# Plain 4-byte attention projections, full-height second expert product and one-product biases in a four-phase transformer kernel

## The chip, the cores and the metric

The kernel runs on one core of one Trainium2 chip. The metric is the device time of one execution in microseconds. The kernel before takes 1519.26 us in the median of 3 runs (1517.28 to 1524.6).

## The reference

The input is x of shape 16 x 512 x 128 (16 sequences of 512 tokens, model width 128), all float32. Four residual blocks follow one another; each first takes a layer norm of x over its last axis.

```python
x = x + attn_a(layernorm(x))      # 8 heads of 16, softmax(QK^T/4)V, then @ Wo + bo
x = x + ffn(layernorm(x))         # 8 experts, top 2 by softmax(xn @ gate^T), weights renormalised
x = x + attn_b(layernorm(x))      # 64 heads of 2: causal linear attention with cumulative sums
x = x + ffn(layernorm(x))         # the same experts again

# attn_a: Q, K, V = xn @ Wq + bq, xn @ Wk + bk, xn @ Wv + bv
# ffn, for each expert e: h = xn @ w1[e] (128 -> 2*176); g, u = split(h)
#                         y = (silu(g) * u) @ w2[e]      (176 -> 128)
# attn_b: q, k = softmax over the 2 entries of a head, v; out = cumulative sums; out @ Wo^T + bo
```

## The kernel before

x stays on chip (`x_all`) all the time. Four phases run one after another, with a barrier of all engines between them: attention (0 to about 690 us of the profiled execution), experts `f1` (to about 920), linear attention (to about 1255), experts `f2` (to the end). Inside a phase each engine has its own hand-written list of instructions, and semaphores tie the lists together. Nothing is reordered by a planner: what stands behind a waiting instruction on an engine waits too.

**Attention.** Sequences are pipelined. Body `b` has 32 items (8 heads x 4 chunks of 128 tokens). For each item TensorE computes the scores of sequence `b` (`score`, L782) and those of sequence `b+1` that only serve to find the row maxima (`largest`, L759). Both use 64 rows of the array (three stacked 16-row pieces plus the maximum), on opposite halves. After each four items four products with the values follow (`weigh`, L794), each 32 columns wide, side by side. VectorE reduces the maxima (L1002), ScalarE takes exponentials (L917). Other work is put in at fixed items: `project` for sequence `b+2` at items 10, 13, 16 and 19 (norm transposes, Q, K, V), `turn_back` and `project_out` for `b-1` at items 11 and 15, router logits of `b-2` at item 0.

Products of exact float32 size are done in this phase as three products of float32r halves (`three_products`, L76 to L81): each operand is split in a high part (a rounding copy on ScalarE) and a low part (a subtraction on VectorE, `vector_lo`, `out_lo`, `Route.vector_lo`). The weights are split in `setup` in the same way. Elsewhere (expert and linear phase) operands are plain float32, and one product in the source gives two records of matmul and weight load in the trace. A transpose, and a product of float32r, gives one.

**Experts.** The router wrote each token row, once per chosen expert, into `sorted_rows` in HBM. 71 tiles of 256 rows follow (`TILES`), each with one expert. Step `s` of TensorE does `turn(s)` (two transposes, L1262), `hidden(s-1)` (two products for the first 128 of 176 hidden units, L1272, and one of 112 columns for the other 48, L1276), `turn_back(s-3)` (two transposes, L1292) and `output(s-2)` (L1283 over 128 rows, L1285 over the remaining 48 rows, into the same bank). Sync issues for each tile the rows (132 KB, L1221) and the expert's weights (312 KB, L1229); the weights of tile `i` wait until `output(i-4)` is done, and the rows of tile `i+1` are issued behind them. GpSimd writes each tile back with two indirect DMAs (L1381). ScalarE copies and takes silu, VectorE multiplies.

**Linear attention.** 16 sequences are pipelined over bodies `t`. TensorE: `project(t+1, 1)`, `turn_norm(t+2)`, router ranks, `accumulate` (cumulative sums as products with triangular masks, L1490), `project(t+2, 0)`, `turn_rows`, router logits (L326), `turn_o(t)`, `project_out(t)`. `project` makes two chunks of 256 columns in one bank, each with a plain product (L1473) and a float32r product that adds the bias (L1474): `ones` of 64 rows, `bias` of 64 rows of which two hold the high and the low half. `project_out` does the same for four chunks of 128 columns (L1508, L1509). VectorE's order ends each body with `add_out` (L1667) and the router's statistics. GpSimd does the inverse square roots of both norms and, for earlier sequences, eight indirect DMAs (L563) in each body.

Of the kernel before, what the change touches and what calls it, by code (L numbers as in the profile page):

```python
# [75 lines left out]
def three_products(tensor, out, stationary, moving, start=True, stop=True):  # L76

    (s_hi, s_lo), (m_hi, m_lo) = stationary, moving
    tensor.matmul(out, s_hi, m_hi, start=start, stop=False)
    tensor.matmul(out, s_hi, m_lo, start=False, stop=False)  # L80
    return tensor.matmul(out, s_lo, m_hi, start=False, stop=stop)  # L81


def halves(w):

    return w[0][:, :], w[1][:, :]


# [13 lines left out]
class Norm:  # L102


    def __init__(self, nc, space, sem, x_all, ident, transposed, in_time_order=False,
                 scalar_rows=False, plain=False):
        self.in_time_order = in_time_order
# [10 lines left out]
        if scalar_rows:  # L118
            self.scaled_mean = space.sb("ln_scaled_mean", [P, CH])
            self.shift = space.sb("ln_shift", [P, CH])  # L120
            self.zero = space.sb("ln_zero", [P, CH])
            self.scaled_done = sem(f"{space.tag}_ln_scaled_done")
            self.shift_done = sem(f"{space.tag}_ln_shift_done")
        t = space.tag
        if plain:
            self.turned = [space.sb(f"xn{i}", [P, SEQ]) for i in range(2)]
            self.copied = sem(f"{t}_xn_copied")
        else:
            self.hi = [space.sb(f"xn_hi{i}", [P, SEQ], F32R) for i in range(2)]
            self.lo = [space.sb(f"xn_lo{i}", [P, SEQ], F32R) for i in range(2)]  # L130
            self.hi_done, self.lo_done = sem(f"{t}_xn_hi_done"), sem(f"{t}_xn_lo_done")
        self.plain = plain
# [7 lines left out]

    def halves(self, b_parity):
        return self.hi[b_parity][:, :], self.lo[b_parity][:, :]

    def halves_chunk(self, b_parity, c):
        return (self.hi[b_parity][:, c * P:(c + 1) * P], self.lo[b_parity][:, c * P:(c + 1) * P])
# [46 lines left out]
    def vector_rows(self, dve, b, chunks=range(CH)):  # L192
        if 0 in chunks:
            dve.wait_ge(self.rstd_done, b + 1)
        for c in chunks:
            last = dve.tensor_scalar(self.rows[:, c, :], self.x_all[:, b, c, :], self.moments[:, c, 0:1],
                                     self.rstd[:, c:c + 1], ALU.subtract, ALU.mult)
        if c == CH - 1:
            last.then_inc(self.rows_done, 1)

    def tensor_transposes(self, pe, b):
        pe.wait_ge(self.rows_done, b + 1)
        at_least(pe, self.copied if self.plain else self.lo_done, b)
# [10 lines left out]
    def scalar_hi(self, act, b, parity):  # L214
        act.wait_ge(self.transposes_done, b + 1)
        act.copy(self.columns(self.hi[parity]), self.read_turned()).then_inc(self.hi_done, 1)

    def vector_lo(self, dve, b, parity):
        dve.wait_ge(self.hi_done, b + 1)
        dve.tensor_tensor(self.columns(self.lo[parity]), self.read_turned(),  # L220
                          self.columns(self.hi[parity]).bitcast(F32), ALU.subtract).then_inc(self.lo_done, 1)

    def read_turned(self):
        t = self.transposed[:, :]
        return t.rearrange("d (c p) -> d c p", c=CH) if self.in_time_order else t

    def columns(self, half):

        return half[:, :].rearrange("d (p c) -> d c p", c=CH) if self.in_time_order else half[:, :]


class Route:
# [6 lines left out]
    def __init__(self, nc, space, sem, x_all, ident, gate, dispatch, layer, turned, small, plain=False):  # L239
# [10 lines left out]
        if plain:  # L250
            self.token_columns, self.columns_done = sb("r_columns", [P, SEQ]), sem(f"{tag}_r_columns_done")
        else:
            self.hi, self.lo = sb("r_hi", [P, SEQ], F32R), sb("r_lo", [P, SEQ], F32R)
            self.hi_done, self.lo_done = sem(f"{tag}_r_hi_done"), sem(f"{tag}_r_lo_done")
        self.plain = plain
# [64 lines left out]
    def tensor_logits(self, pe, b):  # L320
        pe.wait_ge(self.columns_done if self.plain else self.lo_done, b + 1)
        at_least(pe, self.logits_copied, b)
        for c in range(CH):
            t = slice(c * P, (c + 1) * P)
            if self.plain:
                last = pe.matmul(self.small_ps[:, c * EXPERTS:(c + 1) * EXPERTS], self.token_columns[:, t],  # L326
                                 self.gate[:, :], start=True, stop=True)
                continue
            gate_hi, gate_lo = self.gate
# [245 lines left out]
def attention_phase(nc, sem, x_all, ident, wq, wk, wv, wo, a, stacks, x_loaded, gate, dispatch, tag):  # L575
# [27 lines left out]
    with ExitStack() as ctx:  # L603
# [129 lines left out]
        def _(pe):  # L733
            def project(b, q, part):
# [9 lines left out]
                if part == 2:  # L744
                    pe.wait_ge(q_lo_done, b + 1)
                    three_products(pe, work_ps[:, :], halves(wk), norm.halves(q)).then_inc(k_proj, 1)
# [1308 lines left out]
```

## Time and profile before

| what | value |
|---|---|
| median of 3 runs | 1519.26 us |
| the profiled execution, its own time | 1528.34 us |
| its span (first to last instruction) | 1526.6 us |
| TensorE busy | 1266.2 us, 83% |
| VectorE busy | 887.1 us, 58% |
| ScalarE busy | 771.0 us, 51% |
| GpSimd busy | 716.8 us, 47% |
| mean granted TensorE clock | 0.881 of full |

The shares are averages over four phases with different limits, so each phase has to be read by itself. Matmul records overlap: the end of one is modelled, and includes the way through the array. How fast TensorE works is therefore read from the distance between starts, not from the length of a record. "PEld" is the loading of the stationary operand, which can run beside the product before it.

### The profile page before, as it was taken

The page shows a single profiled execution, that of the slowest core. Times are in us where ns is not written, and L with a number is a line of the kernel's source. Part 1 is how long each engine was busy: PE and PEld are TensorE (multiplying, and loading weights), DVE is VectorE, ACT ScalarE, POOL GpSimd, SP SyncE. Part 2 cuts the span into 40 slices and gives each one's busy share as a digit, 9 for nine tenths or more (in the row PEclk, how much of TensorE's full clock was granted, in tenths as well). Part 3 has the DMA queues.
Part 4 walks back from the last instruction along what each step waited for, and adds up shares of the span by engine and source line. Part 5 has one row for each costly group of instructions (what it writes and reads, how often), then busy time and mean ns, then how long its engine had stood idle before and what let it go on. Part 6 is the DMA issues. An engine that isn't in the chain of part 4 may idle for free. (4 is left out here: it accounts for less than half of the span.)

```text
span 1526.6 us, 23343 instructions
## 1 busy us (share of the span) xinstructions
PE 1266.2 (83%) x6232; PEld 727.9 (48%) x6232; DVE 887.1 (58%) x2538; ACT 771.0 (51%) x1717; POOL 716.8 (47%) x912
## 2 busy tenths in 40 slices
PE   1899999989898898936999994999999509999950
PEld 1434444444444443324666662666666406666630
DVE  2778878787878886241333334788887613333322
ACT  2277767667776665513555542355554204555520
POOL 3211151515252533242666663237665654666664
PEclk9999989888999998557999995999999659999985
DMA  5334262323232322005667753011110126776648
GB/s 154 51 59 110 54 132 53 73 44 72 46 70 52 73 60 41 13 27 158 196 200 197 199 154 114 28 53 60 50 35 31 42 86 187 197 196 199 197 145 269
DMA packets 106322, 159.55 MB, mean 105 GB/s; under 512 B 23557, under 2 KB 54938, under 8 KB 106192
## 3 DMA queue, kind: packets, MB, share of 16 engines
q1 hardware_dynamic: 88912, 123.93, 32.7%
q0 software_dynamic: 17280, 34.13, 6.7%
q8 instruction: 52, 0.85, 0.2%
q14 instruction: 78, 0.64, 0.2%
HBM read 91.05 MB, written 47.26 MB: 91 GB/s over the span
## 5 line engine op out<-in xcount | busy, mean ns | idle before, releaser
L1002 DVE TENSOR_REDUCE a_neg_max<-a_max 128x1 f32<-128x512 f32 x512 | 339.9, 682 | 100.9 <-PE a_max L759 97.4
L917 ACT ACTIVATE a_probs<-a_score 128x512 f32<-128x512 f32 x512 | 296.2, 597 | 138.0 <-PE a_score L782 136.3
L1381 POOL DMA_INDIRECT token_rows<-f_y_rows,f_rows x284 | 279.1, 983 | 179.6 <-issue 130.4
L782 PE MATMUL a_score<-q_stack,k_stack 64*128 64x512 f32 x512 | 238.9, 520 | 19.5 <-ACT a_probs L917 19.0
L1342 DVE TENSOR_TENSOR f_act<-f_silu,f_main 128x256 f32<-128x256 f32 x142 | 59.8, 421 | 315.2 <-ACT f_silu L1315 315.2
L759 PE MATMUL a_max<-k_stack,q_stack 64*128 64x512 f32 x512 | 237.1, 521 | 4.1 <-DMA k_stack<-a_k_lo 3.1
L782 PEld LDWEIGHTS a_score<-q_stack,k_stack 64*128 64x128 f32 x512 | 95.5, 209 | 178.4 <-ACT a_probs L917 125.3
L794 PE MATMUL a_pv<-a_probs,a_v_ones 128*32 128x512 f32 x1024 | 165.1, 718 | 0.2
L563 POOL DMA_INDIRECT sorted_rows<-a_r_rows,a_r_places x128 | 124.0, 969 | 65.6 <-issue 35.2
L1272 PE MATMUL f_main<-f_x_turned,f_weights 128*128 128x256 f32 x568 | 149.3, 386 | 0.0
L563 POOL DMA_INDIRECT sorted_rows<-b_r_rows,b_r_places x128 | 127.8, 998 | 45.2 <-issue 36.2
L1326 ACT COPY f_y_columns<-f_y 128x256 f32<-128x256 f32 x142 | 52.8, 372 | 128.5 <-PE f_y L1285 128.5
L1262 PE MATMUL f_turned<-ident,f_rows 128*128 128x128 f32 x284 | 63.6, 307 | 62.5 <-DMA f_rows<-sorted_rows 62.5
L1272 PEld LDWEIGHTS f_main<-f_x_turned,f_weights 128*128 128x128 f32 x568 | 98.8, 194 | 8.4 <-issue 0.7
L759 PEld LDWEIGHTS a_max<-k_stack,q_stack 64*128 64x128 f32 x512 | 95.7, 208 | 14.0 <-DVE a_neg_max L1002 8.4
L1285 PE MATMUL f_y<-f_rest_act,f_weights 48*128 48x256 f32 x284 | 98.8, 428 | 0.0
L1315 ACT ACTIVATE f_silu<-f_main 128x256 f32<-128x256 f32 x142 | 54.4, 383 | 70.7 <-PE f_main L1272 70.6
L1310 ACT COPY f_x_turned<-f_turned 128x256 f32<-128x256 f32 x142 | 52.8, 372 | 73.4 <-PE f_turned L1262 73.3
L1276 PE MATMUL f_rest<-f_x_turned,f_weights 128*112 128x256 f32 x284 | 85.8, 384 | 0.0
L1283 PE MATMUL f_y<-f_act,f_weights 128*128 128x256 f32 x284 | 84.8, 380 | 0.0
L546 POOL TENSOR_TENSOR a_r_shifted<-a_r_moments,a_r_eps 128x4 f32<-128x4 f32 x16 | 3.2, 199 | 173.4 <-DVE a_r_moments L407 173.4
L1262 PEld LDWEIGHTS f_turned<-ident,f_rows 128*128 128x128 f32 x284 | 29.5, 144 | 109.3 <-DMA f_rows<-sorted_rows 65.9
(312 smaller groups left out, 2347.4 us busy)
## 6 DMA issues: line engine op xcount, KB each, us to landing
f_weights<-packs SPq DMA_DIRECT2D x142, 312.0 KB, 3.2
f_rows<-sorted_rows SPq DMA_DIRECT2D x142, 132.0 KB, 3.0
q_stack<-a_q_hi SPq DMA_DIRECT2D x64, 128.0 KB
k_stack<-a_k_hi SPq DMA_DIRECT2D x64, 128.0 KB
b_pair<-token_rows SPq DMA_DIRECT2D x32, 256.0 KB, 3.0
f_pair<-token_rows SPq DMA_DIRECT2D x32, 256.0 KB, 4.2
token_rows<-f_y_rows,f_rows POOLq DMA_INDIRECT x284, 3.1
x_all<-in_x SPq DMA_DIRECT2D x16, 256.0 KB, 5.2
```

The costliest lines, as they stand in the source:

```text
L563: pool.indirect_dma_start(out=self.dispatch.sorted_rows[:, :], out_offset=bass.IndirectOffsetOnAxis(ap=self.places[k][i][:, c:c + 1], axis=0),
L759: pe.matmul(max_ps[j % 3][:, :], stacked_head(q_stack, q, h)[:, c * P:(c + 1) * P], stacked_head(k_stack, q, h), start=True, stop=True).th ...
L782: pe.matmul(score_ps[i % 2][:, :], stacked_head(k_stack, q, h)[:, c * P:(c + 1) * P], stacked_head(q_stack, q, h), start=True, stop=True). ...
L794: pe.matmul(pv_ps[32 * side:32 * side + 32, :], v_ones[q][:, c, h, :], probs[i % (2 * BURST)][:, :], start=(c == 0), stop=(c == CH - 1)).t ...
L917: act.activation(probs[i % (2 * BURST)][:, :], score_ps[i % 2][:, :], ACT.Exp, scale=HEAD ** -0.5)\
L1002: dve.tensor_reduce(neg_max[:, h, c:c + 1], max_ps[j % 3][:, :], AX.X, ALU.max, negate=True)\
L1262: last = pe.transpose(turned_ps[i % 2][:, c * P:(c + 1) * P], rows[i % ROW_BUFFERS][:, c, 0:D], ident[:, :])
L1272: last = pe.matmul(main_ps[i % 2][:, half, :], w[:, half * MAIN:(half + 1) * MAIN], x, start=True, stop=True)
L1276: pe.matmul(rest_ps[0:BLOCK3, :], w[:, 2 * MAIN:AT_DOWN], x, start=True, stop=True)\
L1283: pe.matmul(y_ps[:, :], w[:, AT_DOWN:AT_DOWN + D], act_f[i % 2][:, :], start=True, stop=False)
L1285: pe.matmul(y_ps[:, :], w[0:REST, AT_DOWN + D:PACK], rest_f[i % 2][0:REST, :], start=False, stop=True)\
L1381: pool.indirect_dma_start(out=dispatch.token_rows[:, :], out_offset=bass.IndirectOffsetOnAxis(ap=rows[n][:, c, AT_ID:AT_ID + 1].bitcast(U3 ...
```

## The change

Three edits, and the removal of what they make unused.

1. In the attention phase all `three_products` become one plain float32 product. The high and low halves of the normed rows, of the attention output and of the router's rows are replaced by one copy on ScalarE; the subtractions on VectorE go. The weights are used as they are loaded.
2. In the expert phase the product with the last 48 hidden units runs over all 128 rows. The rows above 48 of `rest_f` are set to zero once, at the start of the phase; the weights have finite fill there.
3. In the linear phase the bias is written first, by one float32r product of 512 columns over a whole bank (`start=True`), and the plain products add to it. `ones`, `bias` and `bias_out` have 128 rows where they had 64.

```diff
 # attention, TensorE
                 if part == 1:
-                    pe.wait_ge(norm.lo_done, b + 1)
-                    three_products(pe, work_ps[:, :], halves(wq), norm.halves(q)).then_inc(q_proj, 1)
+                    pe.wait_ge(norm.copied, b + 1)
+                    pe.matmul(work_ps[:, :], wq[:, :], norm.turned[q][:, :], start=True, stop=True).then_inc(q_proj, 1)
...
                     for c in range(CH):
-                        last = three_products(pe, work_ps[:, c * P:(c + 1) * P], norm.halves_chunk(q, c), halves(wv))
+                        t = slice(c * P, (c + 1) * P)
+                        last = pe.matmul(work_ps[:, t], norm.turned[q][:, t], wv[:, :], start=True, stop=True)
...
-                pe.wait_ge(o_lo_done, b + 1)
+                pe.wait_ge(o_copied, b + 1)
                 for c in range(CH):
                     t = slice(c * P, (c + 1) * P)
-                    last = three_products(pe, out_ps[:, c, :], (o_hi[:, t], o_lo[:, t]), halves(wo))
+                    last = pe.matmul(out_ps[:, c, :], o_columns[:, t], wo[:, :], start=True, stop=True)
 # attention, VectorE
-                if part == 3:
-                    norm.vector_lo(dve, b, q)
...
-                        if i == AT_BACK + 1:
-                            out_lo(b - 1)
...
-                        if i == AT_ROUTE_LO:
-                            route.vector_lo(dve, b - 1)
 # experts
-                pe.matmul(y_ps[:, :], w[0:REST, AT_DOWN + D:PACK], rest_f[i % 2][0:REST, :], start=False, stop=True)\
+                pe.matmul(y_ps[:, :], w[:, AT_DOWN + D:PACK], rest_f[i % 2][:, :], start=False, stop=True)\
...
+            for i in range(2):
+                last = dve.memset(rest_f[i][:, :], 0.0)
+            last.then_inc(rest_cleared, 1)
+            dve.wait_ge(rest_cleared, 1)
 # linear
+                pe.matmul(proj_ps[n][:, :, :], weights.ones[:, :],
+                          weights.bias[:, :].unsqueeze(1).to_broadcast([P, 2, 2 * P]), start=True, stop=False)
                 for j in range(2):
-                    c, out = 2 * n + j, proj_ps[n][:, j, :]
-                    pe.matmul(out, norm.turned[b % 2][:, c * P:(c + 1) * P], weights.w[:, :], start=True, stop=False)
-                    last = pe.matmul(out, weights.ones[:, :], weights.bias[:, :], start=False, stop=True)
+                    c = 2 * n + j
+                    last = pe.matmul(proj_ps[n][:, j, :], norm.turned[b % 2][:, c * P:(c + 1) * P], weights.w[:, :],
+                                     start=False, stop=(j == 1))
...
+                pe.matmul(small_ps[:, :].rearrange("p (c o) -> p c o", c=CH), weights.ones[:, :],
+                          weights.bias_out[:, :].unsqueeze(1).to_broadcast([P, CH, D]), start=True, stop=False)
                 for c in range(CH):
                     t = slice(c * P, (c + 1) * P)
-                    pe.matmul(small_ps[:, t], o_columns[:, t], weights.wo[:, :], start=True, stop=False)
-                    last = pe.matmul(small_ps[:, t], weights.ones[:, :], weights.bias_out[:, :], start=False, stop=True)
+                    last = pe.matmul(small_ps[:, t], o_columns[:, t], weights.wo[:, :], start=False, stop=(c == CH - 1))
...
-        self.bias, self.bias_out = sb("bias", [64, 2 * P], F32R), sb("bias_out", [64, D], F32R)
-        self.ones = sb("ones", [64, P], F32R)
+        self.bias, self.bias_out = sb("bias", [P, 2 * P], F32R), sb("bias_out", [P, D], F32R)
+        self.ones = sb("ones", [P, P], F32R)
```

The router's logits in the attention phase change in the same way as V (`tensor_logits`: four plain products where twelve float32r products stood). In `setup` the five splits on ScalarE and VectorE go, and the weights' loads count one semaphore.

## Rows read from the trace of the kernel before

**Rows 1.** Stages of the run: length, busy us (instructions) of each engine, PEclk, DMA share, GB/s.
```profile
115.00:400.00 285.00, 262.80 (x1539) 119.99 (x1538) 230.47 (x577) 203.81 (x415) 94.26 (x136) 0.90 0.36 74
...
610.00:620.00 10.00, 9.74 (x33) 3.27 (x29) 2.28 (x11) 5.11 (x11) 0.00 (x0) 0.50 0.01 2
...
720.00:900.00 180.00, 179.76 (x855) 125.26 (x856) 65.62 (x185) 91.80 (x244) 119.91 (x123) 1.00 0.70 197
...
1000.00:1200.00 200.00, 189.67 (x828) 122.12 (x827) 160.56 (x521) 102.25 (x218) 129.33 (x180) 0.97 0.14 45
```

**Rows 2.** Timeline of TensorE's products, expert phase: start, us from first to last end.
```profile
800.07 0.44 PE L1262 MATMUL f_turned<-ident,f_rows 128*128 128x128 f32 x2
800.35 1.03 PE L1272 MATMUL f_main<-f_x_turned,f_weights 128*128 128x256 f32 x4
...
801.64 0.38 PE L1292 MATMUL f_back<-ident,f_y_columns 128*128 128x128 f32 x2
801.86 0.60 PE L1283 MATMUL f_y<-f_act,f_weights 128*128 128x256 f32 x2
802.39 0.70 PE L1285 MATMUL f_y<-f_rest_act,f_weights 48*128 48x256 f32 x2
803.01 0.44 PE L1262 MATMUL f_turned<-ident,f_rows 128*128 128x128 f32 x2
```

**Rows 3.** Timeline of TensorE's weight loads in the same tile.
```profile
801.75 0.30 PEld L1283 LDWEIGHTS f_y<-f_act,f_weights 128*128 128x128 f32 x2
802.39 0.29 PEld L1285 LDWEIGHTS f_y<-f_rest_act,f_weights 48*128 48x128 f32 x2 [0.33 <-issue]
```

**Rows 4.** Timeline of GpSimd at the end of the first expert phase.
```profile
915.02 0.98 POOL L1381 DMA_INDIRECT token_rows<-f_y_rows,f_rows  x1 [0.31 <-issue]
916.31 0.98 POOL L1381 DMA_INDIRECT token_rows<-f_y_rows,f_rows  x1 [0.30 <-issue]
```

**Rows 5.** Sync's issue of a tile's rows, and the landing of line L1221's DMAs.
```profile
872.10 0.34 SPq L1221 DMA_DIRECT2D f_rows<-sorted_rows  x1
...
DMA to landing us min/median/max: 2.3/3.0/4.8
```

**Rows 6.** Timeline of TensorE's products, linear phase: projection and output projection.
```profile
1101.66 0.70 PE L1473 MATMUL b_proj<-b_w,b_xn 128*128 128x256 f32 x2
1102.29 0.38 PE L1474 MATMUL b_proj<-b_bias,b_ones 64*128 64x256 f32 x1
1102.61 0.91 PE L1490 MATMUL b_cum<-b_features,b_until 128*128 128x384 f32 x2
...
1113.12 0.49 PE L1508 MATMUL b_small<-b_wo,b_o_columns 128*128 128x128 f32 x2
...
1113.80 0.49 PE L1508 MATMUL b_small<-b_wo,b_o_columns 128*128 128x128 f32 x2
```

**Rows 7.** VectorE in the linear phase: line L1667 in all, and two sums of waits.
```profile
L1667 DVE TENSOR_TENSOR x_all<-x_all,b_small x16: 686/686/690, 969.3 to 1206.7; 128x512 f32<-128x512 f32 x16
...
DVE x_all L1667 <- PE b_small L1509: 28.1, 16, 5.4
...
DVE b_features L1625 <- ACT b_features L1566: 23.0, 20, 2.9
```

**Rows 8.** Timeline of GpSimd in the linear phase: first of eight DMAs, and what follows them.
```profile
1086.90 1.04 POOL L563 DMA_INDIRECT sorted_rows<-b_r_rows,b_r_places  x1 [1.66 <-DVE b_r_places L496]
...
1096.96 0.21 POOL L168 TENSOR_TENSOR b_ln_shifted<-b_ln_moments,b_ln_eps 128x4 f32<-128x4 f32 x1
...
1098.86 0.20 POOL L546 TENSOR_TENSOR b_r_shifted<-b_r_moments,b_r_eps 128x4 f32<-128x4 f32 x1
```

**Rows 9.** Timeline of TensorE's products, attention: Q projection and V projection.
```profile
402.30 0.50 PE L79 MATMUL a_work<-a_xn_hi,a_wq_hi 128*128 128x512 f32 x1
...
403.19 0.50 PE L782 MATMUL a_score<-q_stack,k_stack 64*128 64x512 f32 x1
...
409.26 0.33 PE L79 MATMUL a_work<-a_wv_hi,a_xn_hi 128*128 128x128 f32 x1 [0.43 <-DVE a_k_lo L994]
...
410.75 0.49 PE L782 MATMUL a_score<-q_stack,k_stack 64*128 64x512 f32 x1
```

More of the change, by code:

```diff
@@ L117, in __init__ @@
         self.transposed = transposed
[L118 to L123, printed above, removed]
-        t = space.tag
[L125 to L132, printed above, removed]
+        self.scaled_mean = space.sb("ln_scaled_mean", [P, CH])
+        self.shift = space.sb("ln_shift", [P, CH])
+        self.zero = space.sb("ln_zero", [P, CH])
+        self.scaled_done = sem(f"{space.tag}_ln_scaled_done")
+        self.shift_done = sem(f"{space.tag}_ln_shift_done")
+        t = space.tag
+        self.turned = [space.sb(f"xn{i}", [P, SEQ]) for i in range(2)]
+        self.copied = sem(f"{t}_xn_copied")
         self.stats_done = sem(f"{t}_ln_stats_done")
@@ L190, in scalar_rows @@
             last.then_inc(self.rows_done, 1)
[L192 to L199, printed above, removed]
     def tensor_transposes(self, pe, b):
         pe.wait_ge(self.rows_done, b + 1)
-        at_least(pe, self.copied if self.plain else self.lo_done, b)
+        at_least(pe, self.copied, b)
         for c in range(CH):
@@ L212, in scalar_columns, with __init__ @@
         act.copy(self.turned[parity][:, :], self.transposed[:, :]).then_inc(self.copied, 1)
[L214 to L229, printed above, removed]
 class Route:
     STEPS, RANK_STEPS, TABLE_STEPS = 16, 2, 13
-    def __init__(self, nc, space, sem, x_all, ident, gate, dispatch, layer, turned, small, plain=False):
+    def __init__(self, nc, space, sem, x_all, ident, gate, dispatch, layer, turned, small):
         self.buffers, self.groups = ROUTE_BUFFERS[layer], GROUPS[layer]
@@ L954, in body @@
                         route.scalar_copies(act, b - 1)
-                    if before and i == AT_ROUTE_HI:
-                        route.scalar_hi(act, b - 1)
+                    if before and i == AT_ROUTE_COLUMNS:
+                        route.scalar_columns(act, b - 1)
             act.wait_ge(consts_loaded, CONSTS)
@@ L1923, in run_phases @@
     with phase_semaphores(nc) as own:
-        linear_phase(nc, own, x_all, ident, linear, w["gate"][2], dispatch, "b")
+        linear_phase(nc, own, x_all, ident, linear, w["gate"], dispatch, "b")
     with phase_semaphores(nc) as own:
@@ L1968, in _ @@
         def _(act):
-            for name in split:
-                act.wait_ge(loaded[name], 16)
-                act.copy(whole(out[name][0]), whole(raws[name])).then_inc(hi_done, 1)
+            act.wait_ge(loaded, 16 * len(split))
             linear_weights.scalar(act)
```

108 lines of the change are left out of this document (30 added, 78 removed).

## The prediction

> **What bounds the kernel now.** I read the busy shares by slice first, to separate the four phases, then the table of stages with the granted clock, then a few microseconds of each engine's timeline in each phase. The stages [rows 1] say that TensorE is the limit almost everywhere: busy 262.8 of 285 us in attention, all of 180 us in the expert phase, 190 of 200 in the linear phase. Busy is no proof, so the reader is to look at the distances between starts. In the expert phase a tile repeats with no wait on any engine's result, from 800.07 to 803.01, so 2.94 us [rows 2]. There TensorE is the bound, to the nanosecond. In the linear phase VectorE and TensorE wait for each other in turn; in attention TensorE leads and stands idle for 8% of the time. In setup the changed splits lie beside loads that come later than they do, and x itself lands later still: I cost that edit at 0.
>
> **Experts, step by step.** Four records of L1272 and two of L1276 take from 800.35 to 801.64: 1.29 for six, 0.215 us for each record of 256 columns [rows 2]. Two transposes take 801.64 to 801.86, 0.22. These are the prices where the weight load is hidden: the load for L1283 starts at 801.75, before its product at 801.86 and beside the transposes [rows 3]. The load for the 48-row product starts with the product itself, at 802.39, after 0.33 us of idle put down to nothing. It pays: L1283 occupies 0.53 before its 48-row neighbour comes, against 0.43; L1285 occupies 0.62 against 0.43; the transposes after it 0.28 against 0.22. That is 0.10 + 0.19 + 0.06 = 0.35 us for each tile, and the work left is 2.59 us. The number of records and of columns stays the same, so a product over 128 rows costs what L1283 costs. Upper end: 0.35 x 142 tiles = 50 us. Lower end 0: that the idle time is a wait and not the height. I take the upper mechanism because L1474 in the linear phase, also short of 128 rows and with no wait of its own in the code, shows the same pattern (below).
>
> What is late next: GpSimd. Its two indirect DMAs come at least 1.29 us apart when nothing holds them (915.02, 916.31) [rows 4], 2.58 for each tile, a tie with 2.59. And Sync's rows: the rows of a tile were issued at 872.10 and are needed two tiles after the end of the product that freed the weights, at 870.8 + 2 x 2.94 = 876.7, which leaves 4.6 us; with 2.59 it is 3.9, against a landing of 3.0 in the median and 4.8 at most [rows 5]. DMA is busy 0.70 at 197 GB/s [rows 1], and would be 0.80. So a part of the tiles will wait for their rows. I take 0.30 us for each tile: 42 us. The two clears of `rest_f` lie beside the first rows' load: 0.
>
> The Trainium skill ("TensorEngine Tiling (Array Packing)", Key Properties) says that changing the tiling mode drains TensorE; the rows agree with that. Its page "TensorE: Matmul & The Clock Gate", section "Part 3: Packing small matmuls — row/col tiling", says that weight loads overlap matmuls in flight only when their row groups differ. By that rule a 128-row load hides beside nothing, and the expert edit would bring 0; [rows 3] speak against it. It is a rival below.
>
> **Linear, step by step.** One chunk of the projection, plain product and bias, runs from 1101.66 to 1102.61: 0.95 us [rows 6]. Its columns at the rates above (two records of 0.215, and 256 float32r columns, which at one 512-column product in 0.22 or so are 0.11) are 0.54. For four chunks 3.8 us become two times (0.22 + 4 x 0.215) = 2.2: 1.6 less. A chunk of the output projection takes 1113.12 to 1113.80, 0.68, four are 2.7; after, 0.22 + 8 x 0.11 = 1.1: 1.6 less. TensorE gives up 3.2 us of a body of (1206.7 - 969.3)/15 = 15.8 us [rows 7]. VectorE waits 28.1 + 23.0 = 51 us in this phase for exactly these two results [rows 7], 3.2 us in each body; it could follow all the way: 51 us is the upper end. But GpSimd can't: eight indirect DMAs from 1086.90 to 1096.96 are 10.1, the first norm's four steps 1.9 (to 1098.86), the router's four the same kind, so 1.9: 13.9 us, plus the wait of 1.66 for places that every second body has [rows 8] and that shrinks with the earlier projection. Between 13.9 and 15.8, with a place wait of 0.4 on average: 14.3, so 1.5 us in each of 16 bodies, 24 us. Lower end 10 (only the first bodies, where GpSimd is not yet loaded, and the last). In the bias edit float32r weights of 128 rows replace 64; nothing in the trace says that they cost more.
>
> **Attention, step by step.** Q takes from 402.30 to 403.19, 0.89 for three products of 512 columns [rows 9]. Plain, 512 columns are two records of 0.43 (twice the 256-column record), and what is not columns in the slot of now, 0.89 - 3 x 0.22 = 0.23 towards its narrower and lower neighbours, stays: 1.09.  So Q and K cost 0.2 more each. V takes 409.26 to 410.75, twelve products of 0.11 and a tail [rows 9]; plain it is eight records of 0.11: 0.45 less. Output projection and logits have the same twelve products: 0.45 less each. Sum of a body: 0.4 - 1.35 = -0.95 us. VectorE loses three passes over 512 columns; it is busy 230 of 285 us [rows 1], so this is relief and not gain, apart from bodies that route a group. The waits for the low halves before Q, output and logits go; next late there is ScalarE's copy, which was in the same chain before. V still waits for `k_lo` (0.43 [rows 9]), and K is 0.2 longer, so that wait may grow by 0.2. ScalarE is busy 204 of 285 us and takes some of the gain back. 14 full bodies at 0.8 make 11; the last two bodies run at half clock (the stage from 610 us [rows 1]), where a record of 128 columns saved is worth 0.22; 20 fewer of them are 4, of which I take 3; the first sequence's chain is one VectorE pass shorter, 1. Together 15 us, between 0 (all of it turned into waits) and 25 (fewer spells at half clock).
>
> **Sum.** 42 + 24 + 15 = 81 us. The profiled execution took 1528.3, 9 above the median of the runs: 1528.3 - 81 = 1447 on its own basis, and 1519.3 - 81 = **1438 us** for the median.
>
> **Rivals.**
> - *The transfers take over in the expert phase.* For: 0.80 of DMA time and 3.9 us for a landing that reaches 4.8. Against: the DMA engines have a queue of four weights and eight rows. If a tile takes 2.80 instead of 2.64, the expert term is 0.14 x 142 = 20: 1519 - 59 = 1460. Up to 1475 with a linear term of 10 as well.
> - *The height doesn't matter, only the count.* Expert term 0; in the linear phase three bias products stand where eight did, and five times 0.32 (1102.29 to 1102.61 [rows 6]) less 0.11 of columns go, 1.05 us in 16 bodies, 17; attention 15: 1519 - 32 = 1487. For: the page's rule. Against: the load at 801.75.
> - *More than forecast.* VectorE and GpSimd let the linear phase go by 38, attention gives 22 because the short logits leave fewer spells at half clock, experts 50: 1519 - 110 = 1409.
> - *Slower: the clock of attention.* From 610 to 620 TensorE is busy 9.74 of 10 us and yet granted 0.50, 1.2 GHz, where only scores and value products are left in a body [rows 1]; in the full bodies it is 0.90. What lifts the clock there is the work that the change shortens. A body holds 33 us of busy TensorE at 0.90. To lose the 81 us, each of 14 bodies must grow by 5.8 us, which is so when the mean clock falls to 0.9 x 33/38.8 = 0.76. At 0.72 the time would be 1519 - 81 + 14 x 8.2 = 1553. Against: Q and K become longer full-array products, and the logits, the emptiest stretch, shorter.
>
> **How the numbers follow.** Forecast 0.66, transfers 0.12, height 0.08, more 0.10, clock 0.04. The range goes to the "more" case and to the first rival's far end: 1408 to 1472. Below and above it I leave 0.05 and 0.13. About 0.5% (8 us) is what a measurement of this kernel tells from no change. Slower needs the clock, 0.03; within 0.5% 0.03, weak forms of the same and of "height"; faster 0.94.
>
> **What the profile after would show.** Expert tile about 2.6 us, no idle before the load of L1285's successor; if GpSimd binds, its DMAs stand 1.29 apart throughout; if rows bind, TensorE's transposes wait for `f_rows`. Linear bodies near 14.3 us, VectorE's two waits near 0, and TensorE idle behind VectorE. Attention bodies 0.8 us shorter, Q's slot 1.09, V's 1.04. A tile at 2.9 would prove me wrong on the height, a granted clock under 0.85 in attention on the rest.

## The result, and the profile after

| | before | after |
|---|---|---|
| median | 1521.93 us (1517.28 to 1537.62, 4 runs) | 1432.5 us (1424.16 to 1438.27, 4 runs) |
| ratio, 95% interval | | 0.9443 (0.9391 to 0.9495) |
| the profiled execution, span | 1526.6 us | 1436.5 us |
| mean granted clock | 0.881 | 0.892 |

The kernel is 5.6% faster. The forecast was 1438 us. The two profiled spans differ by 90.1 us. To see where they went I took the same events in both traces and subtracted. The first turn is the first transpose of a pass over the 71 expert tiles; the last scaling is VectorE's last product of that pass (`f_y_rows`).

| stretch | before | after | difference | forecast |
|---|---|---|---|---|
| attention, to the first turn of the experts | 699.7 | 683.7 | -16.0 | -15 |
| experts, both passes, first turn to last scaling | 432.5 | 386.8 | -45.7 | -42 |
| linear phase with its start and tail | 341.9 | 312.4 | -29.5 | -24 |
| end, after the last scaling | 52.5 | 53.6 | +1.1 | 0 |

The stages of the changed kernel, with the columns of [rows 1]:

```profile
115.00:400.00 285.00, 256.42 (x1461) 106.61 (x1461) 221.04 (x565) 207.91 (x424) 94.32 (x136) 0.92 0.39 75
610.00:620.00 10.00, 10.00 (x35) 4.39 (x34) 2.31 (x14) 4.74 (x9) 0.00 (x0) 0.50 0.01 2
700.00:870.00 170.00, 169.67 (x913) 144.17 (x912) 69.84 (x195) 92.09 (x262) 126.78 (x130) 1.00 0.75 222
925.00:1125.00 200.00, 177.53 (x877) 123.65 (x877) 174.99 (x558) 114.65 (x246) 138.42 (x187) 0.99 0.15 49
```

TensorE still never stops in the expert phase (third line). In the linear phase (last line) VectorE is now nearly as busy as TensorE, 175 against 177.5 of 200 us, where [rows 1] have 161 against 190. One expert tile on TensorE, to be laid beside [rows 2]:

```profile
791.03 0.38 PE L1175 MATMUL f_turned<-ident,f_rows 128*128 128x128 f32 x2
791.25 1.03 PE L1185 MATMUL f_main<-f_x_turned,f_weights 128*128 128x256 f32 x4
792.12 0.59 PE L1189 MATMUL f_rest<-f_x_turned,f_weights 128*112 128x256 f32 x2
792.55 0.38 PE L1205 MATMUL f_back<-ident,f_y_columns 128*128 128x128 f32 x2
792.77 0.60 PE L1196 MATMUL f_y<-f_act,f_weights 128*128 128x256 f32 x2
793.20 0.59 PE L1198 MATMUL f_y<-f_rest_act,f_weights 128*128 128x256 f32 x2
793.63 0.38 PE L1175 MATMUL f_turned<-ident,f_rows 128*128 128x128 f32 x2
```

The tile is 791.03 to 793.63, 2.60 us. L1196 and L1198 each occupy 0.43, and the transposes behind them 0.22: the three surcharges 0.10, 0.19 and 0.06 are gone. Their weight loads, beside [rows 3]:

```profile
792.66 0.30 PEld L1196 LDWEIGHTS f_y<-f_act,f_weights 128*128 128x128 f32 x2
792.99 0.41 PEld L1198 LDWEIGHTS f_y<-f_rest_act,f_weights 128*128 128x128 f32 x2
793.42 0.35 PEld L1175 LDWEIGHTS f_turned<-ident,f_rows 128*128 128x128 f32 x2
```

The load for L1198 starts at 792.99, 0.21 before its product at 793.20 and beside the product of L1196. Before, it started with its product. GpSimd in the same stretch, beside [rows 4]:

```profile
790.35 0.98 POOL L1298 DMA_INDIRECT token_rows<-f_y_rows,f_rows  x1 [0.30 <-issue]
791.66 0.98 POOL L1298 DMA_INDIRECT token_rows<-f_y_rows,f_rows  x1 [0.33 <-issue]
792.95 0.98 POOL L1298 DMA_INDIRECT token_rows<-f_y_rows,f_rows  x1 [0.30 <-issue]
```

They start 1.31 and 1.29 apart, two to a tile, so a tile takes GpSimd as long as TensorE. The transfers of rows from 700 to 870 us, the last figure being the median from issue to landing:

```profile
f_rows<-sorted_rows SPq DMA_DIRECT2D x64, 132.0 KB, 2.7
```

Rows land in 2.7 us and DMA is busy 0.75 of the time, not 0.80. Leaving out the first three tiles of each pass, one tile of the first pass and four of the second took more than 2.8 us from turn to turn.

A linear body, beside [rows 6]: output projection, then the first half of the projection.

```profile
1021.29 0.52 PE L1425 MATMUL b_small<-b_bias_out,b_ones 128*128 128x512 f32 x1
1021.65 1.05 PE L1429 MATMUL b_small<-b_wo,b_o_columns 128*128 128x128 f32 x8
1022.46 0.48 PE L1388 MATMUL b_proj<-b_bias,b_ones 128*128 128x512 f32 x1
1022.78 1.03 PE L1392 MATMUL b_proj<-b_w,b_xn 128*128 128x256 f32 x4
1023.65 0.60 PE L168 MATMUL b_work<-ident,b_ln_rows 128*128 128x128 f32 x4
```

Output projection: 1021.29 to 1022.46, 1.17 us (forecast 1.1, before 2.7). Half a projection: 1022.46 to 1023.65, 1.19 (forecast 1.08, before 1.9). The 512-column bias product occupies 0.36 and 0.32 where 0.22 was taken. So TensorE gives up 2.95 us for each body instead of 3.2. The waits of the phase, 925 to 1140 us (waiting instruction, whom it waited for, sum, times, longest), for which [rows 7] have 28.1 and 23.0:

```profile
ACT b_r_rows L293 <- POOL b_r_shift L480: 46.2, 15, 5.1
...
DVE b_features L1545 <- ACT b_features L1486: 16.8, 10, 3.4
...
DVE x_all L1587 <- PE b_small L1429: 6.6, 6, 3.7
```

Attention, Q and V, beside [rows 9]. Each product is followed by the score that marks the end of its slot:

```profile
396.18 1.13 PE L668 MATMUL a_work<-a_xn,a_wq 128*128 128x512 f32 x2
397.24 0.50 PE L708 MATMUL a_score<-q_stack,k_stack 64*128 64x512 f32 x1
...
403.39 1.16 PE L676 MATMUL a_work<-a_wv,a_xn 128*128 128x128 f32 x8 [0.39 <-DVE a_k_lo L919]
404.48 0.50 PE L708 MATMUL a_score<-q_stack,k_stack 64*128 64x512 f32 x1
```

Q's slot is 1.06 (forecast 1.09), V's 1.09 (forecast 1.04, before 1.49), and V's wait for `a_k_lo` has not grown (0.39 us, before 0.43).

### The profile page after: what moved, and what is told of

Same layout as the page of the kernel before. It is cut to its first block and busy times, and to the rows that moved or that the text cites. A ratio compares the mean times of both kernels' runs of the same rounds, so it can differ in the third digit from the quotient of the medians.

```text
span 1436.5 us, 22713 instructions
## 1 busy us (share of the span) xinstructions
PE 1144.3 (80%) x5928; PEld 696.6 (48%) x5928; DVE 856.5 (60%) x2489; ACT 756.9 (53%) x1712; POOL 725.8 (51%) x912
## 5 line engine op out<-in xcount | busy, mean ns | idle before, releaser
L1175 PE MATMUL f_turned<-ident,f_rows 128*128 128x128 f32 x284 | 56.3, 281 | 64.5 <-DMA f_rows<-sorted_rows 64.5
L685 PEld LDWEIGHTS a_max<-k_stack,q_stack 64*128 64x128 f32 x512 | 94.9, 207 | 16.8 <-DVE a_neg_max L927 9.7
L1223 ACT COPY f_x_turned<-f_turned 128x256 f32<-128x256 f32 x142 | 53.6, 378 | 75.9 <-PE f_turned L1175 75.7
L1196 PE MATMUL f_y<-f_act,f_weights 128*128 128x256 f32 x284 | 85.2, 382 | 0.0
L1198 PE MATMUL f_y<-f_rest_act,f_weights 128*128 128x256 f32 x284 | 84.5, 379 | 0.0
L1175 PEld LDWEIGHTS f_turned<-ident,f_rows 128*128 128x128 f32 x284 | 39.2, 143 | 82.8 <-DMA f_rows<-sorted_rows 69.9
```

Of the source, the lines that this page charges most:

```text
L685: pe.matmul(max_ps[j % 3][:, :], stacked_head(q_stack, q, h)[:, c * P:(c + 1) * P], stacked_head(k_stack, q, h), start=True, stop=True).th ...
L1175: last = pe.transpose(turned_ps[i % 2][:, c * P:(c + 1) * P], rows[i % ROW_BUFFERS][:, c, 0:D], ident[:, :])
L1196: pe.matmul(y_ps[:, :], w[:, AT_DOWN:AT_DOWN + D], act_f[i % 2][:, :], start=True, stop=False)
L1198: pe.matmul(y_ps[:, :], w[:, AT_DOWN + D:PACK], rest_f[i % 2][:, :], start=False, stop=True)\
```

## The experiments

### Each edit alone

Three kernels, each the kernel before with one of the three edits and nothing else. Only the main lines stand here; the clears of `rest_f`, the bias of the output projection and the other products of attention change as in the whole edit.

```diff
 # experts only
-                pe.matmul(y_ps[:, :], w[0:REST, AT_DOWN + D:PACK], rest_f[i % 2][0:REST, :], start=False, stop=True)\
+                pe.matmul(y_ps[:, :], w[:, AT_DOWN + D:PACK], rest_f[i % 2][:, :], start=False, stop=True)\
 # linear only
-        self.ones = sb("ones", [64, P], F32R)
+        self.ones = sb("ones", [P, P], F32R)
...
+                pe.matmul(proj_ps[n][:, :, :], weights.ones[:, :],
+                          weights.bias[:, :].unsqueeze(1).to_broadcast([P, 2, 2 * P]), start=True, stop=False)
...
 # attention only
-                    three_products(pe, work_ps[:, :], halves(wq), norm.halves(q)).then_inc(q_proj, 1)
+                    pe.matmul(work_ps[:, :], wq[:, :], norm.turned[q][:, :], start=True, stop=True).then_inc(q_proj, 1)
```

> The kernel before with the expert edit alone: the second product of the last 48 hidden units runs over 128 rows. Height theory (a product lower than the 128 rows of its neighbours can't have its weights loaded beside them, nor theirs beside it): a tile of 2.60 to 2.65 us where it was 2.94, 43 us less in all, ratio about 0.972. Wait theory (the 0.33 us before that load was a wait for a semaphore): 2.94 and no change; the gain of the whole change then came from elsewhere. If the parts don't add up, less than 43.

> The kernel before with the linear edit alone: bias as one 512-column product of 128 rows that opens its bank. The whole change took 31 us out of this phase: if the parts add up, 31 less here, ratio about 0.980, and GpSimd without idle time from the fifth body on, bodies of 15.0 us. If GpSimd's limit is not real and the attention edit helped (its router writes), it is over 3 us off from that.

> The attention edit alone: experts and linear phase as before. If the parts add up: 16 us less, ratio about 0.989, of which some 5 are less time at half clock and some 11 are fewer weight loads. Rival: the gain was the luck of the clock in the profiled executions; then the ratio is 0.995 or nearer to 1.

The kernel before took 1520.89 us in the median beside these three.

| edit alone | median | ratio to before (interval) | its own phase |
|---|---|---|---|
| experts | 1484.51 | 0.9742 (0.9651 to 0.9833) | tile 2.60 in the median, 2.65 in the mean |
| linear | 1491.0 | 0.9806 (0.9715 to 0.9898) | 15 bodies 214.6 us (before 237.3) |
| attention | 1508.49 | 0.9878 (0.9773 to 0.9983) | 15 bodies 527.7 us (before 542.3) |

The three savings are 2.6, 1.9 and 1.2%, 5.7% together, against 5.6% for the whole. Each has an interval of about 0.9 to 1.1% to either side, so the edits neither help nor hinder each other as far as this can tell. The attention edit alone is the weakest: its interval reaches to 0.9983, so the rival that its gain is the luck of the clock (a ratio of 0.995 or nearer to 1) isn't excluded by this run. In the stretches of the table of phases, each edit alone took out 42.5 us (experts), 29.6 (linear) and 16.3 (attention), the whole change 45.7, 29.5 and 16.0. (The 31 us in the expectation above are these 29.5 and the change in the time from first turn to first scaling of the second expert pass, 1.9.)

The rival that the height doesn't matter gave 0 to the expert edit alone; it brings 2.6%, and on TensorE it is a pure change of height, with the same number of records and columns. One line of the tile in that kernel, at full height beside a kernel that is otherwise the one before:

```profile
801.15 0.41 PEld L1285 LDWEIGHTS f_y<-f_rest_act,f_weights 128*128 128x128 f32 x2
```

Its product stands at 801.36, again 0.21 later.

### Linear phase: the number of bias products, or their height

Two halves of the linear edit, on the kernel before. The first has the 512-column products with 64 rows; the second keeps the eight short bias products and gives them 128 rows.

```diff
 # count only (projection shown, output projection likewise): bias products of 512 columns, operands still 64 rows high
+                pe.matmul(proj_ps[n][:, :, :], weights.ones[:, :],
+                          weights.bias[:, :].unsqueeze(1).to_broadcast([64, 2, 2 * P]), start=True, stop=False)
 # height only
-        self.bias, self.bias_out = sb("bias", [64, 2 * P], F32R), sb("bias_out", [64, D], F32R)
-        self.ones = sb("ones", [64, P], F32R)
+        self.bias, self.bias_out = sb("bias", [P, 2 * P], F32R), sb("bias_out", [P, D], F32R)
+        self.ones = sb("ones", [P, P], F32R)
```

> The kernel before with the count half of the linear edit alone: one bias product of 512 columns for each bank, but still of 64 rows. The linear edit as a whole made the 15 bodies 214.6 us where they were 237.3. Height theory: 3 of 8 low products are left in a body, each paying about 0.3 us for its loads, so TensorE saves 2.3 of 3.2 us and the bodies take 215 to 222 us. Count theory (each product costs a slot, whatever its height): 214.6.

> The kernel before with the height half of the linear edit alone: eight bias products as before, but of 128 rows. Height theory: a projection chunk takes 0.54 us where it took 0.95 and a chunk of the output projection 0.33 where it took 0.68, TensorE saves 3.0 us of a body, the 15 bodies take 215 us. Count theory: 237 us as before.

TensorE's products of count only, then of height only:

```profile
1101.24 0.49 PE L1471 MATMUL b_proj<-b_bias,b_ones 64*128 64x512 f32 x1
1101.67 1.13 PE L1475 MATMUL b_proj<-b_w,b_xn 128*128 128x256 f32 x4
1102.63 0.60 PE L205 MATMUL b_work<-ident,b_ln_rows 128*128 128x128 f32 x4
```

```profile
1101.80 0.59 PE L1473 MATMUL b_proj<-b_w,b_xn 128*128 128x256 f32 x2
1102.05 0.47 PE L1474 MATMUL b_proj<-b_bias,b_ones 128*128 128x256 f32 x1
1102.36 0.59 PE L1473 MATMUL b_proj<-b_w,b_xn 128*128 128x256 f32 x2
...
1109.57 0.43 PE L1508 MATMUL b_small<-b_wo,b_o_columns 128*128 128x128 f32 x2
1109.76 0.31 PE L1509 MATMUL b_small<-b_bias_out,b_ones 128*128 128x128 f32 x1
1109.90 0.44 PE L1508 MATMUL b_small<-b_wo,b_o_columns 128*128 128x128 f32 x2
```

| | half a projection | output projection | TensorE for each body | 15 bodies | whole kernel, one execution |
|---|---|---|---|---|---|
| before | 1.90 | 2.7 | 6.5 | 237.3 | 1517.73 |
| count only | 1.39 | 1.52 | 4.3 | 217.5 | 1505.27 |
| height only | 2 x 0.55 | 4 x 0.33 | 3.5 | 210.8 | 1500.16 |
| both (the change) | 1.19 | 1.17 | 3.55 | 213.9 | |

Height alone already brings TensorE to the time of both, and the phase with it; joining the bias products adds nothing to it that shows here. One 64-row product in its place among 128-row ones costs 0.20 at the projection (1.39 against 1.19) and 0.35 at the output projection (1.52 against 1.17). Either half of the edit alone brings most of the gain. 15 bodies within 4 us of each other can't be told apart here: the changed kernel itself had 213.9 and, in the control below, 219.8, of which one body of 20.7 us makes the difference. The last column holds one execution each, and other phases differ in it too; the theories are told apart by the slots and the bodies.

### Experts: from what height the load is hidden, and what binds now

```diff
 # 96 rows in place of 128
-                pe.matmul(y_ps[:, :], w[:, AT_DOWN + D:PACK], rest_f[i % 2][:, :], start=False, stop=True)\
+                pe.matmul(y_ps[:, :], w[0:96, AT_DOWN + D:PACK], rest_f[i % 2][0:96, :], start=False, stop=True)\
 # no second product with the 48 hidden units
-                pe.matmul(y_ps[:, :], w[:, AT_DOWN:AT_DOWN + D], act_f[i % 2][:, :], start=True, stop=False)
+                pe.matmul(y_ps[:, :], w[:, AT_DOWN:AT_DOWN + D], act_f[i % 2][:, :], start=True, stop=True)\
+                    .then_inc(down_done, 1)
                 pe.wait_ge(rest_act_done, i + 1)
-                pe.matmul(y_ps[:, :], w[:, AT_DOWN + D:PACK], rest_f[i % 2][:, :], start=False, stop=True)\
-                    .then_inc(down_done, 1)
```

> The changed kernel with the expert phase's second product over 96 rows, three quarters of the array. If every height under 128 exposes the loads: tiles of 2.9 us, 43 us more in all. If only heights of 64 and less do (96 is no size that the array can be halved to): tiles of 2.60 us as with 128.

> The changed kernel without the second product of the 48 hidden units (left out; the output is not the reference's), so TensorE has 2.16 us of work for a tile. If GpSimd's two indirect DMAs set the tile now (1.30 each): 2.60 us as before, and no gain is left for TensorE there. If TensorE still set it, alone: 2.2 us, 55 us less. If rows land too late: between the two, with transposes that wait for rows.

Products and then a weight load with 96 rows (1429.16 us in one execution, the tile 2.60 in the median):

```profile
790.39 0.60 PE L1196 MATMUL f_y<-f_act,f_weights 128*128 128x256 f32 x2
790.83 0.60 PE L1198 MATMUL f_y<-f_rest_act,f_weights 96*128 96x256 f32 x2
791.26 0.38 PE L1175 MATMUL f_turned<-ident,f_rows 128*128 128x128 f32 x2
```

```profile
790.61 0.41 PEld L1198 LDWEIGHTS f_y<-f_rest_act,f_weights 96*128 96x128 f32 x2
```

The load begins 0.22 before its product, as with 128 rows. So it is not "less than the full array" that costs, but heights of 64 (count only, above) and 48 [rows 3]. The Trainium skill ("TensorEngine Tiling (Array Packing)", section "Tiling Modes") lists row modes of 128, 64 and 32 only; by that 48 rows are in the 64-row mode and 96 rows in the same mode as 128, and these runs agree.

Without the second product (1423.11 us in one execution) TensorE has 0.43 us less to do in each tile, 61 us in all, yet the tiles took 2.60 and 2.57 in the mean of the two passes. GpSimd in that kernel:

```profile
790.06 0.98 POOL L1297 DMA_INDIRECT token_rows<-f_y_rows,f_rows  x1 [0.30 <-issue]
791.35 0.98 POOL L1297 DMA_INDIRECT token_rows<-f_y_rows,f_rows  x1 [0.30 <-issue]
792.63 0.98 POOL L1297 DMA_INDIRECT token_rows<-f_y_rows,f_rows  x1 [0.30 <-issue]
```

A DMA every 1.29 us is 2.58 for each tile, and in the two passes 97 and 99% of them start at most 1.33 us after the one before. The tie that the prediction named is real. TensorE's tiles are uneven there, 2.38 and 2.43 in the median and some far longer: Sync's issue of rows waits for GpSimd's writes, 18 us in the first pass, and the rows come later for it. Both passes together became 9 us shorter than in the changed kernel (377.5 against 386.8), so little is left to be had from TensorE alone.

### Linear phase: is it GpSimd?

VectorE takes over two of GpSimd's four steps for each norm (the router's class changes likewise).

```diff
+    def vector_ready(self, dve, b):
...
+        dve.tensor_scalar(self.shifted[:, :], self.moments[:, :, 1], EPS, None, ALU.add)
+        dve.tensor_scalar(self.scaled_mean[:, :], self.moments[:, :, 0], -1.0, None, ALU.mult)\
...
-                norm.gpsimd_rstd(pool, b)
-                norm.gpsimd_shift(pool, b)
+                norm.gpsimd_short(pool, b)
```

> The changed kernel with GpSimd relieved in the linear phase: of the four steps of each norm's inverse root GpSimd keeps two (power, one product), VectorE does the addition of epsilon and the change of sign. GpSimd loses 4 steps or 1.2 to 1.5 us of a 15.0 us body, VectorE gains 4 steps or 0.5 us. GpSimd theory (it sets the body after the change): bodies of about 13.8 us, the phase 10 to 14 us shorter, about 1420 us. VectorE theory (it is the limit, GpSimd merely full): 0 to 8 us longer.

Measured: 1432.42 us, ratio 0.9406 (0.9353 to 0.9459), 15 bodies 212.3 us. In the middle of the phase the bodies alternated between 13.0 and 16.4 to 17.0. In the short ones GpSimd waited 2.0 to 2.5 us for others and VectorE 0 to 0.6; in the long ones GpSimd 0.3 and VectorE 1.2. So the theory that GpSimd alone sets the body fell: take work away from it, and a pair of bodies takes the same time. The mean of a short and a long body is 14.7 to 15.0 there; in the changed kernel (14.0 and 16.0) it is 15.0. That VectorE holds the time in its place is likely in the short bodies and isn't shown for the long ones, since VectorE also got work here.

### Attention: VectorE's relief, and the clock

The edit takes three VectorE passes out of each body. The first experiment puts three idle ones back. The second runs the router's logits three times over.

```diff
 # three passes back
+                dve.tensor_tensor(idle_out[:, :], idle_in[:, :], idle_in[:, :], ALU.subtract).then_inc(idle_done, 1)
 # logits three times (attention phase only)
-            last = pe.matmul(self.small_ps[:, c * EXPERTS:(c + 1) * EXPERTS], self.token_columns[:, t],
-                             self.gate[:, :], start=True, stop=True)
+            for again in range(1 if self.layer else 3):
+                last = pe.matmul(self.small_ps[:, c * EXPERTS:(c + 1) * EXPERTS], self.token_columns[:, t],
+                                 self.gate[:, :], start=True, stop=True)
```

> The changed kernel with the three passes of VectorE over 512 columns put back into each body of the attention phase, at their old items, on tiles of their own, so that only VectorE's time is back and no chain (their result is not used). TensorE theory: 0 to 4 us more. VectorE theory (the attention term is VectorE's relief): 10 to 16 us more.

> The changed kernel with each product of the router's logits in the attention phase issued three times: 24 records of 8 columns where 8 stand. TensorE theory with an even clock: 16 records of 0.11 us are 1.8 us in each of 16 bodies, 28 us more, the granted clock from 115 to 400 us stays near 0.92. Clock theory (this is the stretch after which the clock falls to 1.2 GHz): the clock there falls under 0.88 and the time grows by 40 us or more.

Three passes back: 1438.33 us, ratio 0.9433 (0.9365 to 0.95), 15 attention bodies 534.3 us against 527.2. In the medians that is 6 us, in this stretch 7, all of it before the last two bodies, which took 65.0 in both. It lies between the two theories (0 to 4, and 10 to 16), and its size isn't shown: the intervals overlap, and other profiles of the same attention code (96 rows, no second product, GpSimd relieved, the control below) had 517.6 to 523.6 for the 15 bodies.

Logits three times: 1494.09 us, ratio 0.9799 (0.9729 to 0.9869). That is 60 us for products whose own time at an even clock is 28. The products of one body:

```profile
408.44 4.02 PE L267 MATMUL a_work<-gate,a_r_columns 128*128 128x8 f32 x24
412.39 0.79 PE L709 MATMUL a_score<-q_stack,k_stack 64*128 64x512 f32 x1
```

In the changed kernel eight such records occupied 0.99, so 24 would be 3.0 at full clock; they occupied 3.95, and the score behind them shows 0.79 where it is 0.47 to 0.50 at full clock. Here the piece of 8-column products, with TensorE busy all through, ends at the lower of the two clock levels (0.50 is granted from 410 to 413 us), and what follows pays. The granted clock from 115 to 400 us was 0.86, against 0.92.

### The logits cut in two

If one piece of 8-column products brings the clock down, two shorter ones with scores between them should do it less. Chunks 0 and 1 go to the last item of the body before; nothing is added or left out. The changed kernel itself ran beside it as the control.

```diff
...
-                        route.tensor_logits(pe, b - 2)
+                        route.tensor_logits(pe, b - 2, (2, 3))
...
+                    if before and i == ITEMS - 1:
+                        route.tensor_logits(pe, b - 1, (0, 1))
```

> The changed kernel with the router's logits products of attention (four chunks of 8-column products, each chunk 32 rows by 8 columns several times, about 1 us of TensorE in one piece per body) split in two: chunks 0 and 1 run one body earlier, at the last item, chunks 2 and 3 at the first item; nothing is added or left out. Theory 'the clock': tripling these products cost 60 us where their even-clock time is 28 us, and the granted clock of 115 to 400 us fell from 0.92 to 0.86, so the piece of 8-column products is what brings the clock down; cut in two it should do so less: clock of 115 to 400 us about 0.94, attention 5 to 10 us shorter than in the changed kernel run beside it, 1420 to 1430 us. Rival 'only their own time': the tripled products cost more because TensorE had more to do in other places as well; then the split is worth 0, plus or minus 2 us, and the clock stays at 0.91 to 0.92.

> The changed kernel itself, as the control of the run before it on the same chip. Both theories: 1425 to 1440 us, ratio to the kernel before 0.944 (0.939 to 0.950); the spread between its own executions should come from attention, whose last body has taken 20 to 30 us in different profiles of the same code.

| | median | ratio to before (interval) | span and granted clock of its executions |
|---|---|---|---|
| logits split | 1407.62 (1404.71 to 1414.8, 6 runs) | 0.9267 (0.9216 to 0.9317) | 1403.0 to 1413.1, 0.917 to 0.924 |
| the change again | 1433.22 (1424.55 to 1437.61, 6 runs) | 0.9414 (0.9362 to 0.9466) | 1422.8 to 1435.8, 0.896 to 0.911 |

The split is 25.6 us faster than the change, more than the 5 to 10 that I expected, and no execution of one kernel reaches into the range of the other. The rival that the tripled products had cost only their own time gave the split 0, plus or minus 2 us; it fell. First its logits, then stages of it, then the same stages of the control:

```profile
406.93 0.61 PE L267 MATMUL a_work<-gate,a_r_columns 128*128 128x8 f32 x4
407.54 0.46 PE L710 MATMUL a_score<-q_stack,k_stack 64*128 64x512 f32 x1
407.67 0.47 PE L687 MATMUL a_max<-k_stack,q_stack 64*128 64x512 f32 x1
408.06 0.61 PE L267 MATMUL a_work<-gate,a_r_columns 128*128 128x8 f32 x4
```

```profile
115.00:560.00 445.00, 396.12 (x2353) 168.79 (x2352) 358.38 (x957) 331.22 (x677) 167.27 (x233) 0.97 0.38 74
560.00:620.00 60.00, 45.65 (x259) 20.12 (x257) 29.13 (x127) 38.40 (x79) 20.40 (x28) 0.94 0.07 20
```

```profile
115.00:560.00 445.00, 392.75 (x2279) 164.25 (x2280) 349.23 (x931) 323.30 (x658) 164.32 (x231) 0.94 0.36 72
560.00:620.00 60.00, 54.19 (x265) 21.80 (x264) 32.15 (x117) 36.56 (x75) 14.25 (x20) 0.80 0.13 28
```

The two halves of the piece stand 0.5 us apart, with scores of 512 columns between them. Next a stretch just behind the piece in one body, in the control (whose piece runs from 415.6 to 416.6), then in the split kernel:

```profile
417.00:420.00 3.00, 3.00 (x15) 0.79 (x13) 1.08 (x3) 0.85 (x2) 1.56 (x2) 0.50 0.15 48
```

```profile
409.00:412.00 3.00, 2.55 (x19) 0.82 (x17) 2.50 (x13) 2.08 (x5) 2.37 (x4) 1.00 0.16 49
```

One body proves little, so I counted, over the first 13 pieces of each profile, how often the clock falls to its lower level while the piece runs or within 3 us behind it:

| logits of attention | falls at the piece, of 13 | falls elsewhere in these bodies |
|---|---|---|
| tripled, 24 records in one piece | 13 | 7 |
| kernel before and others with its attention, 12 records (5 profiles) | 8 to 13 | 6 or 7 |
| changed kernel and others with its attention, one of them with the three passes put back, 8 records (7 profiles) | 5 to 12 | 7 or 8 |
| split, 4 and 4 records | 0 | 6 |

The falls behind the piece are gone with the split, and most of the others stayed. That ties them to the piece of 8-column products. It also shows that going from 12 records to 8, as the change does, did not remove them.

The share of the clock that wasn't granted, times the length of a stretch, is an estimate from above of what the clock costs there. From the end of the first body to that of the 14th it is 15 us with the split and 27 in the control, and that stretch is 11.5 us shorter (447.7 against 459.2; other profiles of the unsplit attention, nothing added, had 458.6 to 467.1). The last two bodies took 49.5 us against 62.9, with 2 us of clock not granted against 19. But the same unsplit attention took 51.0 and 50.9 for its last two bodies in two other profiles (96 rows, no second product) and 62.9 to 65.0 in the rest, so of the 25.4 us by which the attention phase is shorter (first expert turn at 651.4 and 676.8) the 13.4 of the last two bodies may rest on which execution was profiled. For the whole gain the six executions of each kernel stand, and their clocks: 0.917 to 0.924 against 0.896 to 0.911.

In the stretch that I had named before the run, 115 to 400 us, the clock was 0.96 against 0.95 in the control (0.92 in the first profile of the change); there the two barely differ. What isn't shown is that the cut acts through the clock alone: it also moves half the piece one item earlier, and the two can't be told apart with these runs. My own size was too small by a factor of 2.5 at least.

## Why the prediction came out right, step by step

- **Experts, -42: right, -45.7.** All three surcharges went: a tile's work is 2.60 against the 2.59 forecast. I had kept back 0.05 us a tile for late rows and for GpSimd's tie; the means of the two passes were 2.61 and 2.63, so 0.02 to 0.04 were needed.
- **Transfers take over: no.** The landing of rows fell in the median instead of rising, DMA was busy 0.75, and five tiles in 142 took over 2.8 us, which the rival took for the mean. In the control it was ten by the same measure: the margin is thin, but it holds.
- **The height doesn't matter: refuted** by the expert edit alone and by height only. The Trainium skill's rule ("TensorE: Matmul & The Clock Gate", section "Part 3: Packing small matmuls — row/col tiling") that weight loads overlap products in flight only when their row groups differ doesn't hold here: 128-row loads start 0.21 us ahead, beside a 128-row product. The same section also has loads into the background weight buffer pulled ahead, and with that these loads agree. What is exposed is the load after a change of height.
- **Linear, -24: the direction right, the size short by 5.5.** The bodies brought 23.5 where I had 1.5 x 16 = 24 with the first. The start of the phase, before the first body ends, became 6.0 us shorter (54.2 to 48.2), and my sum had 1.5 for it. The floor of 14.3 us a body was met in the mean (213.9 / 15 = 14.26), but partly by luck: it is a mean of bodies of 12.0 at the start and of 14.0 and 16.0, mostly in turn, later, and not set by the engine that I named alone, since a relieved GpSimd waits for others and the pair of bodies takes the same time. Of VectorE's two waits, 28.1 and 23.0 us before, 6.6 and 16.8 are left; the second is a wait for ScalarE, which I had written down as one for TensorE's result and which fell by 6 and didn't go. "Near 0" for both waits was wrong.
- **The count of bias products: credited with too much.** I costed height and count in one number; the count adds nothing that shows once the height is right, and a 512-column bias product occupies 0.32 to 0.36 and not 0.22.
- **Attention, -15: right as a sum, -16.0, and that with luck.** Of the slots, Q 1.06 (1.09), V 1.09 (1.04) and logits 0.99 after 1.43 fit. But the full bodies brought 0.55 us each and not 0.8 (13 of them from 469.4 to 462.2, 7.2 us), the first body brought nothing where I had 1, and the last two brought 7.9 (72.9 to 65.0) where I had taken 3. One term was too large, the other too small, and they cancelled. How much of the 7.2 is slots and how much clock isn't shown: from 115 to 560 us the clock rose from 0.91 to 0.92, worth 4 to 5 us at most. The last two bodies took 50.9 to 65.0 us in profiles of the new attention code and 54.8 to 72.9 in those of the old, and the kernel with the linear edit alone, whose attention is the old one, came to its first turn at 679.6, before the changed kernel's 683.7. A single profile can't carry this term to better than 10 us. The edit alone, over several executions, gives 1.2% (0.2 to 2.3), 18 us.
- **Slower by the clock: the clock's cost is real, the rival's reason was not.** It said that the work which the change shortens lifts the clock. The logits are a part of that work: tripled they lose 60 us and split they win 26, so at least this part brings the clock down. The change made that piece shorter, 1.43 to 0.99, and the clock didn't fall (mean 0.881 before, 0.892 after); that it rose because of the shorter piece isn't shown. I had called it "the emptiest stretch" as an argument against the rival, and priced it nowhere.

## What to carry to other kernels

Look for products of 48 or 64 rows between products of full height: if the load of their weights starts with them instead of ahead of them, make them 128 rows high (zeros in the rest), which cost nothing here and saved 0.20 to 0.40 us each. Before joining small products to save their number, give them the height first and measure. And read the clock just behind a run of products with few columns: if it falls there, try to cut the run in two with wide products between before you shorten anything else.

## What the runs showed of the hardware that was not expected

- Heights of 96 and 128 rows mix free of charge (load 0.22 ahead); 64 and 48 beside 128 don't (0.20 and 0.35 for one 64-row product in the two projections, 0.35 for each expert tile).
- TensorE can be busy 10.00 of 10 us and be granted 0.50 (610 to 620 us of the changed kernel). In the midst of full bodies the clock falls at a piece of 24 8-column records 13 times in 13, at one of 8 records 5 to 12 times, and at two pieces of 4 with wide products between never.
- Indirect DMAs on GpSimd stand 1.29 us apart in the expert phase, from start to start, also where TensorE has 0.43 us less to do in each tile.
